# Half of the even batches' last sums move to ScalarE and GpSimd, and the waits between the stages are reordered

## The edit

In the last block, ScalarE multiplies the four rows of the second tile of every even batch by their weights, in place, and GpSimd adds them to x; VectorE does the rest as before. In the first attention, the transposes `T1` of batch 0 stand in slot 8 instead of 12, the first load of maxima comes ahead of the next batch's store and keys, GpSimd clears its key rows after the first root, ScalarE's wait for the zeros moves to where they are used, and the slots are worked out before the shared expert's addition. In the second attention, the sends of batch 6 are spread otherwise around the two roots. Three blocks begin with an activation of one column (`warm`), and the experts' TensorE reads its owner registers before its first transposes.

```diff
+    def slots_of(t):
+        return {**{v: name for v, name in SLOTS_OF.items() if name != "T1"}, 8: "T1"} if t == -1 else SLOTS_OF
...
@@ attention_a, sync
+                if t == 0:
+                    load_maxima(t, 0)
                 if t + 1 < B:
                     read(sp, ("T0", t + 1))
                     read(sp, ("T1", t + 1))
...
-                if 0 <= t < B:
+                if 0 < t < B:
                     load_maxima(t, 0)
@@ attention_a, gpsimd
-            nc.gpsimd.memset(k_t[64:KROWS + 1].rearrange("p s g t -> p (s g t)"), -1.0).then_inc(keys_made, 1)
-
-            pool.wait_ge(keys_made, 1)
...
                         root(t + 3)
+                        if t == FIRST:
+                            pool.wait_ge(root_ready, 1)
+                            nc.gpsimd.memset(k_t[64:KROWS + 1].rearrange("p s g t -> p (s g t)"), -1.0).then_inc(keys_made, 1)
+                            pool.wait_ge(keys_made, 1)
@@ attention_a, scalar
+                if n == 0 and v % 4 == 3:
+                    act.wait_ge(zeros_made, 1)
...
-            act.wait_ge(zeros_made, 1)
+            act.wait_ge(globals_made, 1)
+            nc.scalar.activation(warm[:], g.minus_half[:], ACT.Exp)
@@ attention_a, vector
                         if v == 19:
+                            router.slots(dve, t - 3)
+                        if v == 21:
                             router.add_shared(dve, t - 3, ps_w[:, bank_of["D", t - 3]], left[bank_of["D", t - 3]])
-                        if v == 21:
-                            router.slots(dve, t - 3)
@@ attention_b
+    def sends_at(t, v):
+        if t == B:
+            return {5: (0,), 9: (1,), 12: range(2, 2 * TOPK)}.get(v, ())
+        return (v - 5,) if 5 <= v < 5 + 2 * TOPK else ()
...
-                    if 5 <= v < 5 + 2 * TOPK and 0 <= t - 2 < B:
-                        router.send(pool, t - 2, v - 5)
+                    if 0 <= t - 2 < B:
+                        for n in sends_at(t, v):
+                            router.send(pool, t - 2, n)
...
+            nc.scalar.activation(warm[:], g.minus_half[:], ACT.Exp)
@@ ffn_experts
-                    turn(t)
                     if t % RING == 0:
                         owners[t // RING] = table_lap(pe, g.owner, registers, t // RING, E - 1)
+                    turn(t)
...
+            nc.scalar.activation(warm[:], g.minus_half[:], ACT.Silu)
@@ combine_and_store
+        def by_pool(b, c):
+            return c == 1 and b % 2 == 0
...
         def _(pool):
             over.load_lasts(pool)
+            n = 0
+            for b in range(B):
+                for k in range(TOPK):
+                    if by_pool(b, 1):
+                        x = g.x[:, b * 2 + 1, :]
+                        pool.wait_ge(scaled, n + 1)
+                        wait(pool, pool_added, n)
+                        nc.gpsimd.tensor_tensor(x, got[:, b % AHEAD, 1, k], x, ALU.add).then_inc(pool_added, 1)
+                        n += 1
...
                 shared.gate(act, b)
+                if by_pool(b, 1):
+                    act.wait_ge(loaded[b % AHEAD], 16 * (b // AHEAD + 1))
+                    for k in range(TOPK):
+                        rows = got[:, b % AHEAD, 1, k]
+                        nc.scalar.activation(rows, rows, ACT.Copy, scale=g.weight[:, b * 2 + 1, k:k + 1]).then_inc(scaled, 1)
...
                     for c in range(2):
-                        combine(b, k, c)
+                        if not by_pool(b, c):
+                            combine(b, k, c)
...
                 if b:
+                    wait(dve, pool_added, adds(b, True))
                     shared.add(dve, b - 1)
```

More of the change, by code:

```diff
@@ L659, in attention_a @@
     FIRST, LAST = -3, B + 4
-    order = [(t, name) for t in range(FIRST, LAST) for v, name in SLOTS_OF.items() if 0 <= t - BEHIND[name] < B]
+    def slots_of(t):
+        return {**{v: name for v, name in SLOTS_OF.items() if name != "T1"}, 8: "T1"} if t == -1 else SLOTS_OF
+    order = [(t, name) for t in range(FIRST, LAST) for v, name in sorted(slots_of(t).items()) if 0 <= t - BEHIND[name] < B]
     bank_of = {(name, t - BEHIND[name]): n % 2 for n, (t, name) in enumerate(order)}
@@ L665, in work_at @@
     def work_at(t, v):
-        if v not in SLOTS_OF:
+        if v not in slots_of(t):
             return None, None
-        b = t - BEHIND[SLOTS_OF[v]]
-        return (SLOTS_OF[v], b) if 0 <= b < B else (None, None)
+        b = t - BEHIND[slots_of(t)[v]]
+        return (slots_of(t)[v], b) if 0 <= b < B else (None, None)
     def slot_before(t, v):
@@ L694, in attention_a @@
         w_qkv, w_o, zeros = m.sb("w_qkv", [P, KD, WQKV]), m.sb("w_o", [P, KD, D]), m.sb("zeros", [P, DW])
+        warm = m.sb("warm", [P, 1])
         ident_b, future_b = m.sb("ident_b", [P, P], BF16), m.sb("future_b", [P, P], BF16)
@@ L2022, in combine_and_store @@
         loaded, added, stored = [m.sem(f"loaded{r}") for r in range(AHEAD)], m.sem("added"), m.sem("stored")
+        scaled, pool_added = m.sem("scaled"), m.sem("pool_added")
         shared.psum(m)
@@ L2025, in combine_and_store, with adds @@
         block = ctx.enter_context(nc.Block(no_gpsimd_drain=True))
+        def by_pool(b, c):
+            return c == 1 and b % 2 == 0
+        def adds(b, pool):
+            return sum(TOPK for n in range(b) for c in range(2) if by_pool(n, c) == pool)
         def load(eng, b):
-            wait(eng, added, (b - AHEAD + 1) * 2 * TOPK)
+            if b >= AHEAD:
+                eng.wait_ge(added, adds(b - AHEAD + 1, False))
+                eng.wait_ge(pool_added, adds(b - AHEAD + 1, True))
             eng.dma_start(got[:, b % AHEAD], g.chosen[b * T * TOPK:(b + 1) * T * TOPK].rearrange("(c p k) d -> p c k d", c=2, p=P)).then_inc(loaded[b % AHEAD], 16)
@@ L2064, in combine @@
             def combine(b, k, c):
-                n, x = (b * TOPK + k) * 2 + c, g.x[:, b * 2 + c, :]
+                x = g.x[:, b * 2 + c, :]
                 dve.wait_ge(loaded[b % AHEAD], 16 * (b // AHEAD + 1))
-                wait(dve, added, n - 1)
+                wait(dve, added, adds(b, False) + (k if by_pool(b, 1) else k * 2 + c - 1))
                 nc.vector.scalar_tensor_tensor(out=x, in0=got[:, b % AHEAD, c, k], scalar=g.weight[:, b * 2 + c, k:k + 1], in1=x,
@@ L2079, in _ @@
                 else:
-                    dve.wait_ge(added, B * 2 * TOPK)
+                    dve.wait_ge(added, adds(B, False))
                 if b:
+                    wait(dve, pool_added, adds(b, True))
                     shared.add(dve, b - 1)
```

## The program it belongs to

```
x = x + _L0_attn_a_ref(_layernorm(x, axis=-1), ...)
x = x + _L0_ffn_ref(_layernorm(x, axis=-1), ...)
x = x + _L0_attn_b_ref(_layernorm(x, axis=-1), ...)
x = x + _L0_ffn_ref(_layernorm(x, axis=-1), ...)

# inside _L0_ffn_ref: the routing, and the sum that the last stage computes
scores = jax.nn.softmax(logits, axis=-1)
topk_w, topk_ids = jax.lax.top_k(scores, K)
...
routed = jnp.zeros_like(x).at[tok].add(out_slots * flat_w[order][:, None])
shared = jax.nn.silu(x @ shared_gate_w) * (x @ shared_up_w) @ shared_down_w
out = residual + (routed + shared).reshape(B, S, Hd)
```

## The kernel as it stood

| what | us |
|---|---|
| median of 3 runs (1267.73 to 1274.75) | 1270.76 |
| the profiled execution | 1271.08 |
| its span | 1269.3 |
| TensorE (PE) busy | 1088.9 (86%) |
| VectorE (DVE) busy | 851.1 (67%) |
| ScalarE (ACT) busy | 671.6 (53%) |
| GpSimd (POOL) busy | 618.5 (49%) |
| chain that ended last | PE 2%; all others 0% |

### Profiler output for the unedited kernel

One profiled execution on the slowest core, in us unless ns is written; L12 is line 12 of the kernel. 1 busy time (PEld: TensorE's weight loads), 2 busy tenths in 40 slices (PEclk: granted clock), 3 DMA queues, 4 the chain that ended last, 5 costly groups with the idle time before them and its releaser, 6 DMA issues. The chain is left out here.

```text
span 1269.3 us, 24595 instructions
## 1 busy us (share of the span) xinstructions
PE 1088.9 (86%) x6892; PEld 809.3 (64%) x6892; DVE 851.1 (67%) x2732; ACT 671.6 (53%) x1875; POOL 618.5 (49%) x750
## 2 busy tenths in 40 slices
PE   4588999999845999967999999999999826899978
PEld 2244455555324999954677777777777625799965
DVE  4565788887344766635867878778676535777758
ACT  2155777666622444423777777786877712344421
POOL 3133456666753000034565677786564744566630
PEclk8688999999966999976999999999999967999989
DMA  3466864553337565521010133131200133655444
GB/s 113 84 193 205 249 191 119 153 164 101 98 139 235 162 177 168 168 80 48 18 34 22 53 99 105 51 116 41 95 26 18 43 120 109 190 158 153 143 174 173
DMA packets 118580, 151.99 MB, mean 120 GB/s; under 512 B 13506, under 2 KB 103358, under 8 KB 117296
## 3 DMA queue, kind: packets, MB, share of 16 engines
q1 hardware_dynamic: 77360, 86.67, 23.0%
q0 software_dynamic: 14944, 37.64, 9.0%
q10 hardware_dynamic: 26144, 26.12, 6.5%
HBM read 78.35 MB, written 76.07 MB: 122 GB/s over the span
## 5 line engine op out<-in xcount | busy, mean ns | idle before, releaser
L1815 PE MATMUL f_experts_ps_g<-f_experts_rows_t,f_experts_stage 128*128 128x128 f32 x1536 | 207.8, 279 | 1.0 <-DVE f_experts_act_t L1885 0.6
L1815 PEld LDWEIGHTS f_experts_ps_g<-f_experts_rows_t,f_experts_stage 128*128 128x128 f32 x1536 | 191.0, 196 | 2.2 <-issue 0.8
L1373 POOL TENSOR_SCALAR g_w<-g_w,b_share 128x256 f32<-128x256 f32 x128 | 132.2, 1033 | 113.2 <-DVE b_share L1649 110.4
L1108 DVE TENSOR_REDUCE a_row_max<-a_ps_m 128x2 bf16<-128x512 f32 (+1 forms) x192 | 129.6, 683 | 52.0 <-PE a_ps_m L880 51.0
L1513 ACT ACTIVATE g_w<-b_ps_s,b_peak 128x256 f32<-128x256 f32 x256 | 119.0, 470 | 82.9 <-DVE b_peak L1656 82.2
L1009 ACT ACTIVATE a_probs<-a_ps_s 128x512 f32<-128x512 f32 x192 | 113.7, 603 | 80.8 <-PE a_ps_s L848 80.3
L1366 POOL DMA_INDIRECT b_got<-results,g_slot_out x64 | 69.3, 1083 | 172.2 <-POOLq L139 157.7
L815 POOL TENSOR_SCALAR_AFFINE_SELECT a_probs<-a_probs 128x512 f32<-128x512 f32 x128 | 85.8, 678 | 105.9 <-ACT a_probs L1009 105.3
L1860 POOL DMA_INDIRECT chosen<-f_experts_res,f_experts_target x96 | 97.7, 1017 | 71.7 <-issue 47.7
L1412 PE MATMUL b_ps_s<-b_k_t,b_weights_q_t 128*128 128x256 f32 x512 | 132.6, 381 | 0.0
L1841 ACT COPY f_experts_rows_t<-f_experts_ps_t 128x256 f32<-128x256 f32 x192 | 71.4, 372 | 113.9 <-PE f_experts_ps_t L1806 113.6
(11 more groups left out here) (317 smaller groups left out, 2449.4 us busy)
## 6 DMA issues: line engine op xcount, KB each, us to landing
slots_in<-a_zeros ACTq DMA_DIRECT2D x16, 1040.0 KB, 5.8
f_experts_rows<-slots_in SPq DMA_DIRECT2D x96, 130.0 KB, 2.2
f_experts_rows<-slots_in SPq DMA_DIRECT2D x96, 128.0 KB, 2.2
results<-f_experts_res SPq DMA_DIRECT2D x96, 128.0 KB, 2.0
g_w<-a_scratch SPq DMA_DIRECT2D x48, 192.0 KB
g_w<-in_w ACTq DMA_DIRECT2D x4, 2048.0 KB, 9.4
chosen<-b_zeros SPq DMA_DIRECT2D x8, 1024.0 KB, 6.1
store_got<-chosen SPq DMA_DIRECT2D x8, 1024.0 KB, 10.9
```

Of the source, the lines that this page charges most:

```text
L1108: nc.vector.tensor_reduce(row_max[:, c, first:first + reps], ps_m[:, n % 2].rearrange("p (r s) -> p r s", s=(c + 1) * P), AX.X, ALU.max).t ...
L1373: nc.gpsimd.tensor_scalar(probs[:, n % PROBS, 0], probs[:, n % PROBS, 0], share[:, n % SMALL, 0:1], None, ALU.mult).then_inc(p_scaled, 1)
L1815: last = nc.tensor.matmul(ps_g[:, j % 2, half * P:(half + 1) * P], stage[:, j % STAGES, k, half * INNER:(half + 1) * INNER], rows_t[:, j % ...
```

## Measured

About level: a run takes 0.49% less time than it did.

The changed kernel took 1263.88 us (median of 9 runs, 1259.09 to 1268.37), the kernel before 1270.23 us beside it (9 runs, 1267.73 to 1275.83). The ratio is 0.9951, with a 95% interval of 0.9928 to 0.9974: a gain of 6.2 us, between 3.3 and 9.1 us. The profiled execution has a span of 1265.0 us, 4.3 us under that of before.

What follows compares the result with a forecast made beforehand. In three of four places the kernel was taken to wait in one line of work that nothing hides. The terms 3.3 + 1.3 + 1.9 + 5.4 = 11.9 us take 1270.8 to about 1259 us, range 1252 to 1266.

Steps and rivals of the forecast that it cites:

- The second attention's sends: End of the second attention: with one send ahead of each root, the second root starts near 1024.8 us, 5.4 us gained.
- The start of the first attention: First batch, path to the first scores: transposes in slot 8 gain 3.3 us, the earlier load of maxima 1.3 us.
- the earlier transposes: First attention's start: moved from slot 12 to 8, only transposes (about 1.1 us) lie between; 3.3 us off the path.
- the earlier maxima: First attention's start: the earlier load removes the 1.26 us for which the first score waited, counted as 1.3 us.
- The slots ahead of the addition: End of the first attention: slots come before VectorE's wait and addition, so the ending sends start about 1.9 us earlier.
- The last block: Last stage: ScalarE waits 1.37 us per batch for TensorE, so taking rows from VectorE is worth nothing.
- The other parts: Table loads: counted at nothing, because the forecast took them to be hidden.

## Looking back

### Why the prediction was right in its direction and too high in its sum

The forecast was 1259 us, 11.9 us below the kernel before, with a range of 1252 to 1266. The kernel took 1263.88: inside the range, with about half of the forecast gain (6.2 us by the ratio, between 3.3 and 9.1). The main cause of the gain is the new order of the sends in the second attention, which shortened the stretch around its two roots by 3.8 us. Three things held the gain down: the second root still waited for one send, the moved addition took back 2.5 us, and much of the lead at the start was lost one batch later. The terms of the forecast:

**The second attention's sends: mechanism right, 5.4 us forecast, 3.8 us measured.** This is the largest part of the gain that the traces isolate. With only the sends reordered, the stretch from the last addition to the router's last table took 25.32 us, as in the changed kernel; in all four profiled kernels with the new order it took 25.31 or 25.32 us, in the three with the old order 29.09 or 29.10. By time, that kernel alone was 1.8 us faster (ratio 0.9986, 0.9963 to 1.0008), which neither shows the 3.8 us nor excludes them. The forecast let the second root start when the squares end, and counted nothing for the one send left ahead of it. The squares did end near the forecast time, but in all four kernels with the new order GpSimd first stood idle for 2.44 us before that send, with no wait that the profile shows, and then took 1.10 us for it; the root came 1.7 us after the squares. What GpSimd does in those 2.44 us was not tested.

**The start of the first attention: the step that failed.** The forecast took 3.3 us for the earlier transposes and 1.3 us for the earlier maxima, 4.6 us in all, and assumed that a lead at the first score stays. The move of the transposes brought its 3.3 us (the copy follows its input after 1.1 us instead of 4.4), but the lead at the first score was far larger, 11.0 us. Some 2.0 us of it come from what the forecast counted at nothing: GpSimd no longer clears its key rows ahead of the first root, and a table load of 1.28 us, which the forecast took to be hidden, no longer stands between that root and the first normalisation; the rows show both, no run separates them. Of the 11.0 us only 2.4 us were left at batch 1's maxima. What the next step needed had not come earlier by as much: TensorE works in order, and behind its first score stand the maxima of batch 1, whose queries had moved by less (their issue from 65.47 to 58.90 us). It stood still for 4.99 us and then ran for 13.3 us at a granted clock of 0.50, its lower level. With batch 1's transposes moved as well and the first load of maxima put back behind its queries, so that the queries load earlier, the wait disappeared, the clock in the same stretch was 1.00, batch 1's maxima came 8.5 us earlier, batch 7's 9.0 us, and the kernel took 1257.38 us (ratio 0.9913, 0.9885 to 0.9940), although its first score came 2.5 us later. That shows where the lead went. How much of it is left differs between executions of the same start: batch 1's maxima came at 88.44, 86.68 and 84.66 us in three kernels with the new start and the later queries (waits of 4.99, 4.37 and 2.46 us), at 90.88 to 92.55 in three with the old start. That this is on average (5.2 us) near the forecast's 4.6 us is luck: a lead of twice that size arose, and about half of it was lost.

**The slots ahead of the addition: right at the end, with a price that was missed.** The forecast took 1.9 us from the last batch, and the stretch from the last copy of maxima (316.56 before, 317.18 after) to the last send shrank from 70.49 to 68.70 us, by 1.8. But the reordering holds for every batch. The addition frees a bank of PSUM (the tiles that TensorE writes its results to) that TensorE's next transposes need; two slots later it made them wait three times by about 0.7 us, and batches 3 to 7 took 138.66 us instead of 136.09. With the old order put back for all but the last batch, the wait was gone, the stretch was 136.21 us, and the kernel took 1260.66 us (ratio 0.9926, 0.9899 to 0.9953). In all seven profiled kernels that stretch is 138.5 to 138.9 us with the later addition and 135.9 to 136.2 us with the earlier one. So this part cost about 2.5 us and brought 1.8.

**The last block: nothing forecast, nothing measured.** With only that block changed the kernel took 1269.31 us against 1268.83 (ratio 1.0004, 0.9980 to 1.0027), and the batches stayed 4.36 us apart. VectorE was busy for nearly all of that time, but TensorE set the pace.

**The other parts: nothing seen.** The later blocks' tables are loaded early and the experts read their registers earlier. From the last send of the first attention to the last addition of the second it took 632.0 us before and 633.0 after, and 630.6 to 632.2 us in the other five profiled kernels, with these parts or without; from the router's last table to the end 221.2 us before and 220.8 after. No kernel with these parts alone was timed.

Together: the gain of 6.2 us is the second attention's 3.8 us and, by difference, 2.4 us of the first attention after its losses. With the first attention's changes alone the kernel was 3.9 us faster (1.4 to 6.6), and its last send came 2.9 us earlier; in the changed kernel's profile the last send came 1.2 us earlier. Of what the sum lacks, 1.6 us are missing at the second root, and 2.5 us were taken back by the moved addition. The rest lies at the start, in the wait for the next batch's load and the low clock behind it, and its size differs between executions. How much of the whole time each attention brought can't be said more closely from the times, since their intervals are wider than the terms.

### What to carry to other kernels

A lead won at the head of a pipeline is worth only what the next batch's operands allow: move the second batch's transposes and loads with the first's, or an engine that works in order waits at the next step and, as TensorE did here, goes on at a lower clock. A table load that is hidden inside a block need not be hidden at its head: look for it in the timeline before counting it at nothing. When an order is changed for the sake of the last batch, change it in the last batch alone, and look at what the moved instruction frees (here a PSUM bank) in all the others. Where two engines are both nearly full, see which one the others wait for before taking work from either.

### What the hardware showed that was not expected

The first maxima came 9.3 us earlier, although the store of the transposes was only 5.3 us earlier (24.17 instead of 29.44 us). Before, the last query loads were issued while ScalarE issued five weight loads (34.56 to 37.04 us), and the first matmul followed the last of them by about 7 us (38.04 to 45.22); after, the query loads were issued ahead of those weights, and it followed by about 3 us (32.78 to 35.89). Over all seven profiled kernels this distance is 5.2 to 7.2 us with the old start and 3.1 to 3.9 us with the new one. That the weights had been in the way is argued, not tested. The Trainium skill, "DMA: Bandwidth & Descriptors", section "Issuing engines are not separate DMA queues", says that transfers issued by different engines interleave on the same 16 DMA engines, which would fit.

VectorE's first cast took 1.13 us while GpSimd cleared the key rows (0.81 to 6.02 us), and 0.19 us once the clearing had moved behind it. The timelines of the kernel before and of the kernel after:

```profile
4.97 1.13 DVE L1113 CAST a_ident_b<-g_consts 128x128 bf16<-128x128 f32 x1
```

```profile
4.90 0.19 DVE L1123 CAST a_ident_b<-g_consts 128x128 bf16<-128x128 f32 x1
```

The Trainium skill, "SBUF — State Buffer", section "Who interferes with whom", has an exclusive lock on a port pair that VectorE and GpSimd share. These traces agree: in the three executions with the clearing ahead the cast started at 4.90, 4.97 and 5.21 us and ended at 6.10 or 6.11 us each time, just after the clearing.

The clock at the head of the last block differs from execution to execution of the same code. In the kernel with only the first attention changed, TensorE's stretches there were these (columns as above), beside 0.73 and 0.76 for the first two in the kernel before (7.4 and 5.8 us long):

```profile
1219.10:1227.10 8.00, 4.17 (x13) 0.71 0.84 314
1227.10:1235.40 8.30, 8.30 (x20) 0.50 1.03 410
1235.40:1241.70 6.30, 6.30 (x19) 0.70 1.02 405
```

The three steps took 22.6 us, against 17.6 in the kernel before, whose third (4.4 us) had 1.00. Such a 5 us is as large as most terms of this study, and it is why single times did not decide it and stretches of the traces did.
